# Softmax denominators by way of a 128x8 tile and one row, and a new place for VectorE's small operations, in a two-layer attention kernel

**Profile.** One profiled execution on the slowest core, in us unless ns is written; L12 is line 12 of the kernel. 1 busy time (PEld: TensorE's weight loads), 2 busy tenths in 40 slices (PEclk: granted clock), 3 DMA queues, 4 the chain that ended last, 5 costly groups with the idle time before them and its releaser, 6 DMA issues.

```text
span 544.0 us, 6309 instructions; the slowest of 8 cores (541.7 to 544.0 us)
## 1 busy us (share of the span) xinstructions
PE 526.9 (97%) x2213; PEld 318.6 (59%) x2213; DVE 359.1 (66%) x550; ACT 285.9 (53%) x503; POOL 257.1 (47%) x144
## 2 busy tenths in 40 slices
PE   7999999999999999999999999999999999999997
PEld 5477656556554655445787775654565556454466
DVE  4767718675777477848772873585578557864873
ACT  2654558346745674462165645854484549445410
POOL 3710482955297538380061009185909690947000
PEclk9999999999999999999999999999999999999999
DMA  8120010100010100031010001010001000000004
GB/s 218 55 78 0 2 39 17 43 1 20 19 41 2 57 21 0 4 95 39 2 39 1 0 2 39 2 58 2 20 2 57 0 21 2 18 1 21 0 1 154
DMA packets 9215, 16.23 MB, mean 30 GB/s; under 512 B 2272, under 2 KB 5472, under 8 KB 9184
## 3 DMA queue, kind: packets, MB, share of 16 engines
q1 hardware_dynamic: 8784, 15.50, 9.3%
q10 hardware_dynamic: 400, 0.33, 0.2%
HBM read 10.51 MB, written 2.10 MB: 23 GB/s over the span
## 4 chain that ended last, share of the span: by engine, by line
PE 76%; DVE 11%; ACT 4%; POOL 3%; issue 3%; DMA 1%; SPq 1%; ACTq 0%; DVEq 0%; POOLq 0%
PE bank L989 24%; PE bank L1174 20%; PE bank L1159 10%; PE bank L1058 10%; PE bank L1164 8%; DVE mx L763 6%; POOL sum_pool L567 3%; PE bank L1020 2%; DVE dens L897 2%; DVE k_lh L755 1%; ACT q_hh L625 1%; DMA x_res<-x 1%; PE bank L1074 1%; SPq L465 1%; ACT probs L699 1%
## 5 line engine op out<-in xcount | busy, mean ns | idle before, releaser
L699 ACT ACTIVATE probs<-bank 128x512 f32<-128x512 f32 x256 | 144.4, 597 | 128.1 <-PE bank L1164 127.6
L763 DVE TENSOR_REDUCE mx<-bank 128x1 f32<-128x512 f32 x256 | 162.0, 682 | 60.3 <-PE bank L1058 56.0
L567 POOL TENSOR_TENSOR sum_pool<-sum_pool,probs 128x1024 f32<-128x1024 f32 x68 | 161.8, 2379 | 12.1 <-ACT probs L699 8.4
L1174 PE MATMUL bank<-probs,v_sb 128*64 128x512 f32 x512 | 124.4, 605 | 0.0
L567 POOL TENSOR_TENSOR sum_pool<-sum_dve,probs 128x1024 f32<-128x1024 f32 x14 | 33.2, 2372 | 182.2 <-ACT probs L699 144.1
L1159 PE MATMUL bank<-q_hh,k_lh 128*128 128x512 f32 x256 | 107.1, 419 | 0.0
L1164 PE MATMUL bank<-q_lm,k_h 65*128 65x512 f32 x256 | 101.5, 396 | 0.0
L1058 PE MATMUL bank<-k_lh,q_hh 128*128 128x512 f32 x256 | 89.2, 422 | 4.2 <-DVE mx L763 2.2
L1058 PEld LDWEIGHTS bank<-k_lh,q_hh 128*128 128x128 f32 x256 | 46.2, 189 | 46.9 <-DVE mx L763 26.8
L1159 PEld LDWEIGHTS bank<-q_hh,k_lh 128*128 128x128 f32 x256 | 48.3, 188 | 41.6 <-issue 20.4
L1174 PEld LDWEIGHTS bank<-probs,v_sb 128*64 128x64 f32 x512 | 30.9, 136 | 58.9 <-issue 40.3
(11 more groups left out here) (79 smaller groups left out, 550.9 us busy)
## 6 DMA issues: line engine op xcount, KB each, us to landing
w_stage<-weights SPq DMA_DIRECT2D x15, 512.0 KB, 3.4
recips<-dens SPq DMA_DIRECT2D x96, 32.0 KB, 1.8
y<-x_res SPq DMA_DIRECT2D x8, 256.0 KB, 2.1
x_res<-x SPq DMA_DIRECT2D x3, 512.0 KB, 11.1
sum_pool<-weights SPq DMA_DIRECT2D x1, 512.0 KB, 12.7
x_res<-x ACTq DMA_DIRECT2D x1, 256.0 KB, 6.3
x_res<-x SPq DMA_DIRECT2D x1, 256.0 KB, 6.1
q_lm<-mtile ACTq DMA_DIRECT2D x16, 4.0 KB
```

Of the source, the lines that this page charges most:

```text
L567: gp.tensor_tensor(sum_pool[:, :], (sum_dve if first else sum_pool)[:, :], probs_of(layer, h, tile)[:, :], ALU.add).then_inc(adds_pool, 1)
L699: sc.activation(probs_of(layer, h, j)[:, half_of(n)], bank[SCORE_BANKS[g % 3]][:, :], ACT.Exp, scale=SCALE).then_inc(exps_done, 1)
L763: v.reduce_max(mx[:, t, n:n + 1], ps[:, :], axis=AX.X).then_inc(dve_drained, 1)
L1174: done = mm(o_ps[h % 2][rows_of(half), :], v_sb[:, j, h * D:(h + 1) * D], probs_of(layer, h, j)[:, half_of(half)], start=(j == 0), stop=(j ...
```

**Starting point.**

| what | value |
|---|---|
| time, median of 3 runs | 545.93 us (545.67 to 546.85) |
| the profiled execution | 545.69 us, span of the slowest core 544.0 us |
| TensorE busy | 526.9 us, 97% |
| VectorE busy | 359.1 us, 66% |
| ScalarE busy | 285.9 us, 53% |
| GpSimd busy | 257.1 us, 47% |
| reciprocals on 128x128 pieces | 24, 21.8 us |
| reciprocals on 128x512 banks | 4, 13.4 us |
| transfers to `recips` | 96, median 1.8 us from issue to landing |
| granted TensorE clock | 0.999 |

**Task.**

```python
x_norm = _group_norm(x, norm_w, norm_b)                      # 32 groups
qkv = jnp.einsum('bchw,oc->bohw', x_norm, qkv_w) + qkv_b[None, :, None, None]
q, k, v = ...                                                # 8 heads of 64 channels, 1024 positions
attn = jnp.einsum('bhdi,bhdj->bhij', q * 64 ** -0.5, k)
attn = jax.nn.softmax(attn, axis=-1)
out = jnp.einsum('bhij,bhdj->bhdi', attn, v)
out = jnp.einsum('bchw,oc->bohw', out.reshape(b, c, h, w), proj_w) + proj_b[None, :, None, None]
return x + out
```

**Change tried.** The denominators of heads 0 to 6 now all go through ScalarE's copy. One transfer lays the 1024 different values out as 128x8 (`dens8`), one small reciprocal is taken there, one transfer joins the result to a row (a spare row of `q_lm[0]`, which grows from 65 to 66 partitions), and two transfers spread the row to 64 rows each of `recips`. The additions, reciprocals and normalizations move to other places among VectorE's maxima, and the order of the first items of layer 1 changes, with its banks.

```diff
-SPREAD_DMAS = QUARTERS * D // QP
+SPREAD_DMAS = HALVES
+Q8 = T // P
...
 MIX = ["v0 v1 m0 v2 m1 v3 v4 m2 m3 v5 m4 m5 m6 m7 v6 r0 v7",
-       "v2 m0 v3 m1 m2 v4 m3 m4 v5 m5 m6 m7 v6 r0 v7"]
-MIX_BANKS = [(W0, W1), (W0, W1), (W2, S0), (W0, W1), (W2, S0), (S1, S2), (W0, W1), (W2, S0)]
+       "v2 v3 m0 m1 v4 m2 m3 v5 m4 m5 m6 m7 v6 r0 v7"]
+MIX_BANKS = [[(W0, W1), (W0, W1), (W2, S0), (W0, W1), (W2, S0), (S1, S2), (W0, W1), (W2, S0)],
+             [(W0, W1), (W2, S0), (W0, W1), (W2, S0), (W0, W1), (S1, S2), (W0, W1), (W2, S0)]]
...
 DVE_START = ["lk0a lk1a m0 lq1a lq0a m1 lk0b lq0b lk1b m2 m3 lq1b m4 m5 m6 m7",
-             "lk1a lk0a lq1a lq0a m0 lk0b lq0b m1 lk1b m2 m3 lq1b m4 m5 m6 m7"]
+             "lk1a lk0a lq1a lq0a lk0b lq0b m0 lk1b m1 m2 m3 lq1b m4 m5 m6 m7"]
...
-SPREAD = HEADS - 2
-PIECES = 2
+SPREAD = HEADS - 1
...
-ADD_AT = ((1, 3), (1, 0))
-RECIP_AT = ({(4, 0): [0], (4, 1): [1]}, {(1, 1): [0, 1]})
-NORMALIZE_AT = (6, 4)
+ADD_AT = ((2, 0), (1, 0))
+RECIP_AT = ((3, 2), (2, 0))
+NORMALIZE_AT = (6, 7)
...
-LAST_RECIP_AT = 4
+LAST_RECIP_AT = 6
...
-                    sp.wait_ge(recips_made, PIECES * (layer * SPREAD + h + 1))
-                    for c in range(QUARTERS):
-                        half, part = divmod(c, QUARTERS // HALVES)
-                        for row in range(half * D, (half + 1) * D, QP):
-                            sp.dma_start(recips[row:row + QP, part * QN:(part + 1) * QN],
-                                         dens[c * QP:(c + 1) * QP, :]).then_inc(recips_spread, 16)
+                    nth = layer * SPREAD + h + 1
+                    sp.wait_ge(act_drained, upto("act", layer, ("den", h, 0)))
+                    sp.dma_start(dens8[:, :], dens[0:P:QP, :]).then_inc(dens_split, 16)
+                    sp.wait_ge(recips_made, nth)
+                    sp.dma_start(recip_row, dens8[:, :]).then_inc(recips_joined, 16)
+                    sp.wait_ge(recips_joined, 16 * nth)
+                    for n in range(HALVES):
+                        sp.dma_start(recips[rows_of(n), :], recip_row[0:1, half_of(n)].unsqueeze(1).broadcast_to([1, D, NH])).then_inc(recips_spread, 16)
...
                 spread(layer, 4, 5)
                 ahead(CHUNKS + WV0)
+                spread(layer, 6)
                 ahead(CHUNKS + WV1)
...
-            def reciprocal(layer, h, piece):
-                if piece == 0:
-
-                    dve.wait_ge(act_drained, upto("act", layer, ("den", h, 0)))
-                cols = slice(piece * P, (piece + 1) * P)
-                v.reciprocal(dens[:, cols], dens[:, cols]).then_inc(recips_made, 1)
+            def reciprocal(layer, h):
+                dve.wait_ge(dens_split, 16 * (layer * SPREAD + h + 1))
+                v.reciprocal(dens8[:, :], dens8[:, :]).then_inc(recips_made, 1)
...
-                            for piece in RECIP_AT[h % 2].get((j, n), []) if h > 0 else []:
-                                reciprocal(layer, h - 1, piece)
+                            if h > 0 and RECIP_AT[h % 2] == (j, n):
+                                reciprocal(layer, h - 1)
...
                             if j == LAST_RECIP_AT:
-
-                                den = ("den", h - 1, 0)
-                                dve.wait_ge(filled_dve, upto("filled_dve", layer, den))
-                                v.reciprocal(recips[:, :], bank[den_bank][:, :]).then_inc(dve_drained, 1)
-                                normalize(layer, h - 1)
+                                reciprocal(layer, h - 1)
...
+                normalize(layer, LAST - 1)
                 dve.wait_ge(last_filled, layer + 1)
                 v.reciprocal(recips[:, :], bank[O0][:, :]).then_inc(last_recips, 1)
                 normalize(layer, LAST)
...
-                elif a >= SPREAD:
-
-                    pe.wait_ge(adds_pool, adds_upto("pool", layer, a, JT - 1))
-                    for half in range(HALVES):
-                        done = mm(out[rows_of(half), :], ones[:, :], sum_pool[:, half_of(half)], start=True, stop=True)
-                    done.then_inc(filled_dve, 1)
```

More of the change, by code:

```diff
@@ L96, in mixed @@
         elif kind == "m":
-            items.extend(zip(max_pair(0, n), MIX_BANKS[n]))
+            items.extend(zip(max_pair(0, n), MIX_BANKS[layer][n]))
         else:
@@ L218, in for_act @@
 def for_act(item):
-    return item[0] in ("q", "k", "v", "mrow") or (item[0] == "den" and item[1] < SPREAD)
+    return item[0] in ("q", "k", "v", "mrow", "den")
 def for_dve(item):
-    return item[0] == "max" or (item[0] == "den" and item[1] >= SPREAD)
+    return item[0] == "max"
 def pair_work(kind, order):
@@ L297, in build @@
         q_hh = [sb(f"q_hh{i}", [P, T], F32R) for i in range(3)]
-        q_lm = [sb(f"q_lm{i}", [D + 1, T], F32R) for i in range(3)]
+        q_lm = [sb(f"q_lm{i}", [D + 2 if i == 0 else D + 1, T], F32R) for i in range(3)]
         k_lh = [sb(f"k_lh{i}", [P, T], F32R) for i in range(3)]
@@ L305, in build @@
         dens = sb("dens", [P, QN])
+        dens8 = sb("dens8", [P, Q8])
         recips = sb("recips", [P, NH])
@@ L337, in build @@
         par_loaded = sem("par_loaded")
+        dens_split = sem("dens_split")
+        recips_joined = sem("recips_joined")
         recips_spread = sem("recips_spread")
@@ L386, in build @@
         block = ctx.enter_context(nc.Block())
+        recip_row = q_lm[0][D + 1:D + 2, :].bitcast(F32)
         def half_of(n):
@@ L559, in add @@
                         before = (layer, h - 1) if h > 0 else (layer - 1, LAST - 1)
[L560 to L563, removed]
+                        pool.wait_ge(filled_act, upto("filled_act", before[0], ("den", before[1], 0)))
                 else:
@@ L902, in normalize @@
                     dve.wait_ge(last_recips, layer + 1)
-                elif h >= SPREAD:
-                    dve.wait_ge(dve_drained, upto("dve", layer, ("den", h, 0)))
                 else:
@@ L937, in _ @@
                                 mine.append((item, bank[WORK_BANKS[turn % 3]]))
-                            elif for_dve(item):
-                                den_bank = WORK_BANKS[turn % 3]
                             turn += 1
@@ L1163, in scores @@
                     pe.wait_ge(mrow_landed, 16 * (layer * HEADS + h + 1))
-                mm(out, k_h1[s][:, keys], q_lm[s][:, half], start=False, stop=True).then_inc(scores_made, 1)
+                mm(out, k_h1[s][:, keys], q_lm[s][0:D + 1, half], start=False, stop=True).then_inc(scores_made, 1)
             def values(layer, h, j):
```

**Estimate beforehand.** TensorE, busy 97% of the span, was taken as the bound; 3.6 (even heads) + 1.5 (odd heads) + 0.5 (start of layer 1) - 1.5 (layer ends) gave 4.1 us saved: 541.8 us, range 538.5 to 547.0.

**Outcome.** Run time went up by 8.9%.

The kernel became slower by 9%: 593.33 us (median of 4 runs, 592.39 to 597.32) against 545.80 us, ratio 1.0892 with a 95% interval of 1.0864 to 1.092. The prediction had 541.8 us. The profiled execution took 597.32 us, with a span of 595.3 us on its slowest core, 51.3 us more than before.

A forecast was written before the change was run, and what follows sets the result against it.

The forecast's parts named there:

- spreading 1.2 and 1.8 us: At each layer's end: the two spreading transfers take 1.2 us to issue and 1.8 us to land.
- the 1.5 us: At the layer ends: last denominators wait for head 6's normalization, a stall of 0.5 to 1 us per layer, 1.5 together.
- that chain, from 251.6 us on: Layer end: tile 6's addition ends near 251.6, then joining 0.6 and 1.8, spreading 1.2 and 1.8, normalizing 1.41: about 258.6.
- The strongest way to slower: Spreading reads one partition, lands in 6 us; TensorE stalls 4 us more per layer; about 550 us; slower in all 0.18.
- Even heads, 0.6 us each: At the reciprocals of six even heads: 128x8 instead of 128x256 saves about 0.6 us each, 3.6 us.
- Odd heads, 1.5 us in all: At the third tile of odd heads, where both reciprocal pieces stand: half as much saved, 1.5 us in all.
- Head 6's large reciprocal, worth nothing: In head 6: two reciprocals of 3.36 us are saved, but off TensorE's path, so no gain counted.
- Start of layer 1, a gain of 0.5 us: At layer 1's start: a value projection covers TensorE's 1.46 us wait, maxima start later; 0.5 us gained.

**Why the prediction was wrong.**

**The main cause.** The kernel went from 545.8 to 593.3 us because each of the two transfers that spread the reciprocals reads a single partition 64 times. Each transfer writes 128 KB: the same row of 512 reciprocals to 64 partitions. With nothing else changed but the source, the kernel took 544.0 us when the 64 reads came from 64 partitions and 543.6 us when they came from 16 partitions four times each; with 64 different windows of one partition it took 593.8 and 596.4 us. The landing went with it: a median of 8.7 us as changed, 2.3, 2.3 and 8.8 us in those three. Two transfers of 128 KB, landed 10.6 us after the second was issued, passed about 25 GB/s, an estimate from 262,144 bytes in 10.6 us; with 64 sources the DMA view of a like spreading shows up to 240 GB/s.

The Trainium skill, "SBUF — State Buffer", section "Door 1: The DMA port swizzle", says that DMA bandwidth depends on how many of SBUF's 16 ports the partitions reach, and "DMA: Bandwidth & Descriptors", section "Where 436 GB/s comes from", gives 32 bytes at 850 MHz for a port; by these two an estimate for one partition is 27 GB/s. By that rule the trace agrees, at 25 GB/s. No run here tells a limit of the port from one of the partition.

**The step that failed: "spreading 1.2 and 1.8 us".** These are the issue and the landing of the two spreading transfers at a layer's end. The prediction took the landing time of the old transfers (1.8 us), which each read 32 partitions, for transfers that read one. The landing took 10.64 us there instead of 1.8. TensorE waited 16.4 us for head 6's normalization in the two layers together, where the forecast had 0.5 to 1 us in each. With the slower clock behind the waits the layer ends cost 20.6 us, where 1.5 were counted. With 64 sources the landing took 2.3 us, nearly what the forecast had, and TensorE didn't wait there at all; so for a fast landing even the 1.5 us were too much. (The terms of that chain, from 251.6 us on, add up to 258.4 and not to 258.6; nothing hangs on it.)

**What the prediction left out: a transfer also delays other transfers.** It looked for the cost only where the spread reciprocals are used, and there VectorE has slack in most heads. The larger part came by another way. At the end of heads 2, 4 and 6 the spreading holds the 16 DMA engines at about 90%, and the row of maxima for the next head, 4 KB from another issuing engine, lands 4.6 to 7.2 us after its issue, with TensorE waiting for it at the start of heads 3, 5 and 7. The profile shows 19.1 us of such waits in six places, and the stretches around them 30.7 us longer in all. With 16 or 64 sources this wait is absent, with one source it is back at 18.7 us, so the experiments show the link. The Trainium skill, "SBUF — State Buffer", section "Can I just issue two DMAs to hit both halves?", says that all DMAs of a kernel land on the same 16 engines, whoever issues them; the trace agrees, as ScalarE's 4 KB transfer lands only after 4.6 to 7.2 us behind SyncE's.

**What it left out, second: the clock.** A wait of TensorE cost more than its length. Before, 24 projection products took 5.46 us; behind an idle stretch of 2.26 us they took 7.07 us at a granted clock of 0.57. All six waits for the row of maxima, 2.26 to 4.87 us long, had products at about half the clock behind them. The mean clock of the slowest core went from 0.999 to 0.960.

**The strongest way to slower was the right one, and far too small.** The prediction named reads from one partition and gave about 550 us to them, and 18% to slower in all. It let them land in 6 us (a median of 8.7, and 10.6 at the first layer's end, were measured) and counted only the layer ends.

**Even heads, 0.6 us each: right.** The forecast was that a reciprocal over 128x8 in place of one over 128x256 takes 0.6 us out of six even heads. The value blocks around it came from 6.04 to 5.44 us apart, also in the kernel with 64 sources.

**Odd heads, 1.5 us in all: wrong.** The value blocks there are 5.71 us apart before and after (88.02 to 93.73, and 88.24 to 93.95), so the reciprocal did not set their pace. It stood between preparations of the next keys, and VectorE still waited 0.26 us for TensorE's scores at the maxima behind it.

**Head 6's large reciprocal, worth nothing: a little too low.** The forecast had the 3.36 us off TensorE's path. In the last head of each layer two value blocks are 4.82 us apart in the kernel with 64 sources, and were 5.14 before (5.12 with the new start order alone): 0.3 us in each layer. That it is this reciprocal was not tested by itself.

**Start of layer 1, a gain of 0.5 us: wrong.** The new order of layer 1's first items should have covered a wait. The slowest cores' traces show 2.2 us lost there: TensorE waits 1.82 us for a bank where it waited 1.46 us for ScalarE, and the clock falls behind it. With the new order alone the ratio was 1.001 (0.9993 to 1.0027), at most 1.5 us. In that kernel's profiled execution the clock fell on three of eight cores; on the other five the way to layer 1's first value product was still about 0.5 us longer than before, a loss and no gain.

**The rest of the idea holds.** With sources in 16 or 64 partitions, everything else as changed, the kernel was 0.3% faster than before (0.9968, 0.995 to 0.9986; 0.9965, 0.9949 to 0.9981), 1.7 to 1.9 us. The traces show more of it. From the first value product of a layer to its last, the kernel with 64 sources takes 193.8 us in each layer, and the kernel with the new start order alone 196.1 and 195.9 us: 4.4 us less in the two layers, 3.6 of them in the even heads. The start of layer 1 takes about 2 us of it back on the slowest core, where the clock falls behind the wait of 1.82 us (it does so on five of that kernel's eight cores). Cores whose mean clock is given as 1.0 say the same: their spans have a median of 538.4 us with 64 sources, 541.8 with the new start order alone and 541.5 before. The kernels with 16 and 64 sources read a stand-in tile instead of the reciprocals; a version that brings the true reciprocals to 16 partitions was not tried. With the reciprocals in four rows and four transfers that each read one of them, which gives a complete kernel, the time was 572.2 us with a landing of 6.1 us: each transfer still reads one partition.

**What to carry to other kernels.**

Price a transfer by how many partitions it reads as well as by its bytes: 128 KB took 2.3 us out of 16 or 64 partitions and 8.7 us out of one. Spread the sources inside each transfer; several transfers of one source each, issued one behind another, gain little (10 us for all instead of 11.2). And ask of each slow transfer what other, small transfers pass by the same engines, and whether TensorE waits for one of them, for each such wait here was paid twice, in length and in clock.

**What the runs showed of the hardware that was not expected.**

- One source partition passed about 25 GB/s with the DMA engines shown 90% busy (27 GB/s in that stretch), so here a high busy share of the DMA engines didn't mean that much was moved.
- The same wait had different ends on different cores of one execution. After 1.82 us of idle TensorE, a product and 0.29 us more idle, the clock stayed at 1.00 on five of eight cores and fell on three; on the slowest it was 0.63 and then 0.51 for about 4 us. After 1.46 us of idle, in the kernel before, it stayed at 1.00 on all eight. So one core's trace doesn't price such a wait.
- The reciprocal over 128x8 took 191 ns, and over 128x128 927 ns.
